# One DRAM accumulator, 16-bit index lines in pieces, and written-out loops in a two-layer graph network

**Profiler page.** One profiled execution on the slowest core, in us unless ns is written; L12 is line 12 of the kernel. 1 busy time (PEld: TensorE's weight loads), 2 busy tenths in 40 slices (PEclk: granted clock), 3 DMA queues, 4 the chain that ended last, 5 costly groups with the idle time before them and its releaser, 6 DMA issues. The chain is left out here.

```text
span 5833.5 us, 66154 instructions
## 1 busy us (share of the span) xinstructions
PE 4534.9 (78%) x16401; PEld 2350.2 (40%) x16402; DVE 3770.7 (65%) x9308; ACT 2111.6 (36%) x4527; POOL 3197.7 (55%) x2739
## 2 busy tenths in 40 slices
PE   6321189877776888889696689889888888889797
PEld 3100046522222444445464544444444444444453
DVE  6300022377777777777576477778777777877784
ACT  1000012222222332311232456666666666666411
POOL 0777500156665666640133177888878888878400
PEclk9755699888887888889797889999999999999898
DMA  3000031255555555530675778888888888888624
GB/s 141 30 12 15 17 135 47 75 168 172 169 172 141 162 164 167 167 102 24 233 247 191 246 207 209 204 209 206 209 203 206 198 208 213 207 212 199 153 90 143
DMA packets 373687, 914.42 MB, mean 157 GB/s; under 512 B 87655, under 2 KB 113622, under 8 KB 373161
## 3 DMA queue, kind: packets, MB, share of 16 engines
q0 software_dynamic: 219792, 675.73, 45.7%
q1 hardware_dynamic: 140687, 207.79, 10.7%
q10 hardware_dynamic: 12954, 27.93, 1.3%
HBM read 690.67 MB, written 221.00 MB: 156 GB/s over the span
## 5 line engine op out<-in xcount | busy, mean ns | idle before, releaser
L1988 POOL DMA_INDIRECT mid_acc<-m_out,m_il x416 | 773.5, 1859 | 156.0 <-issue 112.3
L724 POOL DMA_INDIRECT s_krow<-mid_att_rows,s_ix x440 | 415.8, 945 | 699.6 <-ACT s_ix L760 458.8
L950 PE MATMUL m_pm<-m_vrow,m_same 128*128 128x512 f32 x880 | 562.2, 729 | 140.3 <-DVE m_vrow L893 118.3
L2278 PE MATMUL m_pws<-m_w,m_hid 32*128 32x512 f32 x832 | 499.4, 681 | 201.5 <-DVE m_hid L2031 191.6
L1976 POOL DMA_INDIRECT m_drow<-mid_drow,m_ig x416 | 475.0, 1142 | 259.3 <-issue 120.1
L877 POOL DMA_INDIRECT m_vrow<-mid_att_rows,m_ix x440 | 464.6, 1056 | 238.9 <-issue 133.0
L798 PE MATMUL s_pq<-queries_q,s_same 128*128 x880 | 496.2, 704 | 117.7 <-DVE s_krow L738 53.7
L422 POOL DMA_INDIRECT mid_slots<-sort_rec,f_row x416 | 423.0, 1017 | 237.0 <-issue 135.7
L1976 POOL DMA_INDIRECT m_srow<-mid_srow,m_ig x416 | 467.3, 1123 | 126.8 <-issue 121.0
L2286 PE MATMUL m_pm<-m_msg,m_same 128*128 128x512 f32 x832 | 503.5, 689 | 42.2 <-issue 19.4
L2279 PE MATMUL m_pwf<-m_w,m_hid 32*128 32x512 f32 x832 | 499.5, 682 | 0.0
(11 more groups left out here) (379 smaller groups left out, 9228.7 us busy)
## 6 DMA issues: line engine op xcount, KB each, us to landing
e_line<-in_src_rows POOLq DMA_DIRECT2D x52, 512.0 KB
m_line<-in_src_rows SPq DMA_DIRECT2D x52, 512.0 KB
mid_att_rows<-f_rows SPq DMA_DIRECT2D x75, 256.0 KB
mid_ys<-e_y SPq DMA_DIRECT2D x57, 256.0 KB
g_q<-mid_qT SPq DMA_DIRECT2D x50, 256.0 KB
g_a<-mid_acc SPq DMA_DIRECT2D x50, 256.0 KB
keep_w<-in_w SPq DMA_DIRECT2D x16, 512.0 KB
s_krow<-mid_att_rows,s_ix POOLq DMA_INDIRECT x440
```

Of the source, the lines that this page charges most:

```text
L724: pool.indirect_dma_start(krow[:, k % SS, :], None, io["att_rows"][1], bass.IndirectOffsetOnAxis(ap=ix[:, k:k + 1], axis=0),).then_inc(s_g ...
L950: pe.matmul(pm[k % 4][:, 0:D], mine, vrow[:, k % SS, :], start=True, stop=True)
L1988: pool.indirect_dma_start(io["acc1"][k % NACC], bass.IndirectOffsetOnAxis(ap=il[:, k // EH, k % EH:k % EH + 1], axis=0), out[:, k % R, :], ...
L2278: pe.matmul(pws[k % 2][:], hid[0:HID, par, cols], w_2[0:HID, :], start=True, stop=True)
```

**Old kernel.**

| what | before |
|---|---|
| median of 3 runs | 5819.15 us (5803.09 to 5838.99) |
| the profiled execution's own time | 5835.28 us |
| its span | 5833.5 us |
| TensorE busy | 4534.9 us (78%) |
| VectorE busy | 3770.7 us (65%) |
| GpSimd busy | 3197.7 us (55%) |
| ScalarE busy | 2111.6 us (36%) |
| mean DMA rate | 157 GB/s |
| queue of GpSimd's indirect DMAs (software) | 675.73 MB, 45.7% of 16 engines' span |
| queue of SyncE's DMAs | 207.79 MB, 10.7% of 16 engines' span |

**Computes.**

```python
# layer 0: attention over the edges of a node
att = jnp.einsum('mhd,mhd->mh', Q[receivers], K[senders]) / np.sqrt(DK)
att = jnp.exp(att + 3.0 - att.max())
...
msg = att[..., None] * V[senders]
agg = jax.ops.segment_sum(msg, receivers, num_segments=N)
# layer 1: messages from rows of both ends, summed at one end
w = ssp(edge_attr @ W_f1) @ W_f2 * (ssp(s0 @ W_s1) @ W_s2)
...
edge_feat = merge_irreps(out0, out1)
out = jax.ops.segment_sum(edge_feat, edge_dst, num_segments=old_x.shape[0])
out = out + self_x
```

**Patch.**

`edges1` has one accumulator (`NACC` is 1), so a scatter waits for the previous tile's; `merge1` reads one, without the addition, and `clear_sums` clears only the spare rows. The lines of node numbers are 16-bit integers, in `edges1` in pieces of 4 tiles with 4 buffers (before: 8 tiles, 2 buffers), in `experts0` as before in pieces of 8. Attributes come in pieces of 4 tiles with 3 buffers, all gather and scatter indices in one load each, node rows and queries of the attention in halves, with two buffers for the rows. On VectorE the steps of that attention move to the end of a tile, the one of k = 15 to k = 14. `scores0` and `messages0` are written out in full, without the hardware loop, and GpSimd's `sem_inc(s_go, 1)` ahead of each gather goes.

```diff
-NACC = 2
+NACC = 1
 def clear_sums(act, s_z, zero, acc, width):
-    rows = acc[1].rearrange("(p r) w -> p (r w)", p=P)
-    for r in range(0, ACCR // P, 2):
-        act.dma_start(rows[:, r * width:(r + 2) * width], zero[:, 0:2 * width]).then_inc(s_z, 16)
     act.dma_start(acc[0][NP:ACCR, :], zero[:, 0:width]).then_inc(s_z, 16)
...
 # scores0 and messages0, on every engine
-                        pool.sem_inc(s_go, 1)
...
-                passes(pool, SN, body)
+                written_out(SN, body)
...
 # experts0
-        line, junk = s.sb("line", [P, 2, EH, P], I32), s.sb("junk", [P, 2, P])
+        line, junk = s.sb("line", [P, 2, EH, P], I16), s.sb("junk", [P, 2, P])
...
 # edges1
-        ig, il = s.sb("ig", [P, 2, 2, EH], I32), s.sb("il", [P, 2, EH], I32)
-        attr = s.sb("attr", [HID, 2, EH * P])
-        line = s.sb("line", [P, 2, EH, P], I32)
+        ig, il = s.sb("ig", [P, 2, ET], I32), s.sb("il", [P, ET], I32)
+        attr = s.sb("attr", [HID, GA, BW])
+        line = s.sb("line", [P, G, B, P], I16)
...
+                def line_in(g):
+                    need(sp, s_same, g - G + 1)
+                    mine = io["src_lines"][BW * g:BW * (g + 1)].partition_broadcast(P)
+                    sp.dma_start(line[:, g % G].rearrange("p t n -> p (t n)"), mine).then_inc(s_line[g % G], 16)
...
+                for g in range(groups + G):
+                    if g < groups:
+                        line_in(g)
+                        attr_in(g)
+                    n, k = g // G - 1, g % G
+                    if 0 <= n < NT and k < 2:
+                        node_in(n, k)
+                    n, k = (g - 6) // G - 1, (g - 6) % G
+                    if 0 <= n < NT and k < 2:
+                        queries_out(n, k)
...
                 def scatter(b, k):
                     t = EU * b + k
-                    if k % EH == 0:
-                        pool.wait_ge(s_il[k // EH], 16 * (b + 1))
                     pool.wait_ge(s_row, t + 1)
                     prev = k - NACC
                     need(pool, s_add[prev % R], 16 * (EU // R * b + prev // R + 1))
                     pool.indirect_dma_start(
-                        io["acc1"][k % NACC], bass.IndirectOffsetOnAxis(ap=il[:, k // EH, k % EH:k % EH + 1], axis=0),
+                        io["acc1"][k % NACC], bass.IndirectOffsetOnAxis(ap=il[:, t:t + 1], axis=0),
                         out[:, k % R, :], None, compute_op=ALU.add,
...
-                        mixer(b, k)
                         if there := at(b, k + PAIR):
                             pair(*there)
...
+                        mixer(b, k)
...
 # merge1
                         sp.dma_start(a0[:, j, :], io["acc1"][0][rows, :]).then_inc(s_in[j], 16)
-                        sp.dma_start(a1[:, j, :], io["acc1"][1][rows, :]).then_inc(s_in[j], 16)
...
-                def sum_edges(i, j):
-                    n = U * i + j
-                    vec.wait_ge(s_in[j], 48 * (i + 1))
-                    vec.tensor_tensor(a0[:, j, :], a0[:, j, :], a1[:, j, :], ALU.add).then_inc(s_agg, 1)
```

More of the change, by code:

```diff
@@ L7 @@
 I32 = mybir.dt.int32
+I16 = mybir.dt.int16
 BF16 = mybir.dt.bfloat16
@@ L164, in clear_sums @@
 def clear_sums(act, s_z, zero, acc, width):
-    rows = acc[1].rearrange("(p r) w -> p (r w)", p=P)
-    for r in range(0, ACCR // P, 2):
-        act.dma_start(rows[:, r * width:(r + 2) * width], zero[:, 0:2 * width]).then_inc(s_z, 16)
     act.dma_start(acc[0][NP:ACCR, :], zero[:, 0:width]).then_inc(s_z, 16)
-    return 16 * (ACCR // P // 2 + 1)
+    return 16
 def load_consts(nc, io, keep):
@@ L696, in scores0 @@
         s_const, s_neg = s.sem("constants"), s.sem("node_numbers")
-        s_go = s.sem("go")
         s_ix = [s.sem(f"indices{h}") for h in range(2)]
@@ L712, in body @@
                         sp.dma_start(line[:, j, :], lines[bass.ds(SQ * b + j, 1), :]).then_inc(s_line[j], 16)
-                passes(sp, SN, body)
+                written_out(SN, body)
             @block.gpsimd
@@ L750, in body @@
                             score(t - 1, (k - 1) % SB)
-                passes(vec, SN, body)
+                written_out(SN, body)
                 score(ST - 1, SB - 1)
@@ L779, in body @@
                             indices(b + 1, 0)
-                passes(act, SN, body)
+                written_out(SN, body)
             @block.tensor
@@ L810, in body @@
                         expand(b, j, node)
-                passes(pe, SN, body)
+                written_out(SN, body)
 def weights0(nc, io, keep):
@@ L1434, in _ @@
                 pool.memset(zero[:], 0.0).then_inc(s_zero, 1)
-                sources = io["src_rows"].rearrange("p t -> (p t)")
+                sources = io["src_lines"]
                 def lines(b):
@@ L1892, in edges1 @@
         W, half = s.sb("w_mix", [P, KC, 3 * D]), s.sb("half", [P, 2])
-        xT, q, key = s.sb("xT", [P, D]), s.sb("q", [P, D]), s.sb("key", [P, D])
+        G, GA, DH2 = 4, 3, D // 2
+        xT, q, key = s.sb("xT", [P, 2, D]), s.sb("q", [P, D]), s.sb("key", [P, D])
         val, kvs = s.sb("val", [P, KC, P + 1]), keep.kv
-        ig, il = s.sb("ig", [P, 2, 2, EH], I32), s.sb("il", [P, 2, EH], I32)
-        attr = s.sb("attr", [HID, 2, EH * P])
-        line = s.sb("line", [P, 2, EH, P], I32)
+        ig, il = s.sb("ig", [P, 2, ET], I32), s.sb("il", [P, ET], I32)
+        attr = s.sb("attr", [HID, GA, BW])
+        line = s.sb("line", [P, G, B, P], I16)
         srow, drow = s.sb("srow", [P, S, SW]), s.sb("drow", [P, SD, DW])
@@ L1907, in edges1 @@
         s_w, s_pre = s.sem("weights"), s.sem("prepared")
-        s_ig, s_il, s_line, s_attr = ([s.sem(f"{n}{h}") for h in range(2)] for n in ("gather_ix", "lead_ix", "line", "attributes"))
+        s_ig, s_il = s.sem("gather_ix"), s.sem("lead_ix")
+        s_line, s_attr = ([s.sem(f"{n}{g}") for g in range(r)] for n, r in (("line", G), ("attributes", GA)))
+        s_x = [s.sem(f"xT_in{k}") for k in range(2)]
         s_g = [s.sem(f"gathered{k}") for k in range(S)]
@@ L1913, in edges1 @@
             "steps", "same", "messages", "sums", "rows"))
-        s_mixw, s_x, s_half, s_qo = (s.sem(n) for n in ("mixer_weights", "xT_in", "half", "q_out"))
+        s_mixw, s_half, s_qo = (s.sem(n) for n in ("mixer_weights", "half", "q_out"))
         s_px, s_q, s_key, s_val, s_kvs, s_kv = (s.sem(n) for n in (
@@ new lines, in attr_in, with node_in, queries_out @@
+                def attr_in(g):
+                    need(sp, s_h, g - GA + 1)
+                    sp.dma_start(attr[:, g % GA, :], io["attr"][:, BW * g:BW * (g + 1)]).then_inc(s_attr[g % GA], 16)
+                def node_in(n, h):
+                    need(sp, s_px, PX * (n - 2) + 3)
+                    cols = slice(DH2 * h, DH2 * (h + 1))
+                    sp.dma_start(xT[:, n % 2, cols], io["xhT"][n][:, cols]).then_inc(s_x[n % 2], 16)
+                def queries_out(n, h):
+                    sp.wait_ge(s_q, n + 1)
+                    cols = slice(DH2 * h, DH2 * (h + 1))
+                    sp.dma_start(io["qT"][n][:, cols], q[:, cols]).then_inc(s_qo, 16)
@@ new lines, in _ @@
+                sp.dma_start(ig[:].rearrange("p k t -> p (k t)"), io["gather_ix"][:, :]).then_inc(s_ig, 16)
+                sp.dma_start(il[:], io["lead_ix1"][:, :]).then_inc(s_il, 16)
+                groups = ET // B
+                for g in range(groups + G):
[8 more added lines that the diff above has]
+                        queries_out(n, k)
@@ L1967, in _ @@
+                sp.wait_ge(s_qo, 32 * NT)
             @block.gpsimd
@@ L1970, in gather @@
                     t = EU * b + k
-                    if k % EH == 0:
-                        pool.wait_ge(s_ig[k // EH], 32 * (b + 1))
                     need(pool, s_msg, t - S + 1)
@@ L1977, in gather @@
                             row, None, table,
-                            bass.IndirectOffsetOnAxis(ap=ig[:, k // EH, n, k % EH:k % EH + 1], axis=0),
+                            bass.IndirectOffsetOnAxis(ap=ig[:, n, t:t + 1], axis=0),
                         ).then_inc(s_g[t % S], 16)
@@ L1998, in body @@
                             scatter(*there)
+                pool.wait_ge(s_ig, 16)
                 for k in range(GATHER):
                     gather(0, k)
+                pool.wait_ge(s_il, 16)
                 for b in range(EB):
@@ L2034, in equals @@
                     q = 4 * b + k // B
-                    vec.wait_ge(s_line[k // EH], 16 * (b + 1))
+                    vec.wait_ge(s_line[q % G], 16 * (q // G + 1))
                     need(vec, s_seg, B * (q - 1))
-                    vec.tensor_tensor(same[:, k // B % 2], line[:, k // EH, k % EH:k % EH + B, :],
+                    vec.tensor_tensor(same[:, k // B % 2], line[:, q % G],
                                       keep.src[:, bass.ds(B * q, B)].unsqueeze(2).broadcast_to([P, B, P]),
@@ L2075, in mixer @@
                         vec.wait_ge(s_px, PX * n + 1)
-                        need(vec, s_qo, 16 * n)
```

(35 more changed lines are left out.)

**Predicted.** It took the wait for the previous scatter's landing to bound the second message passing: +290 us there, -145 us from loops, merge and clearing, sum +145 us, so 5960 us, 8 times in 10 between 5790 and 6120 us.

**Effect.** Run time went up by 4.6%.

The kernel after takes 6104.96 us (median, 6092.01 to 6125.0) against 5840.89 us before (5803.09 to 5854.27): a ratio of 1.0461, 95% interval 1.0437 to 1.0484. The profiled execution spans 6120.3 us against 5833.5.

The account below looks back on a forecast made before the run.

Parts of the forecast that it names:

- The previous scatter's landing, no longer GpSimd's issues, sets the pace.: Second message passing: with one accumulator each scatter waits for the previous one's landing; the two gathers no longer set the pace.
- A tile takes 3.9 us of landing and 1.85 us of issue, 5.75 us, hence +290 us.: Second message passing: 5.5 to 6.0 us per tile instead of 5.05, taken as 5.75; 416 x 0.7 = +290 us.
- The way out that the prediction allowed: Second message passing keeps 5.1 us per tile, loops give back 150 us: 5650 us; faster by over 1% had 0.17.
- Smaller and fewer bytes of input shorten only the landing while a scatter waits for the one before.: Input DMAs: halved line bytes, smaller pieces and indices loaded once ease the queues but shorten only the landing; no size given.
- The loops give back 100 us.: First message passing's two stages without loops: a third of VectorE's some 154 and 144 us idle comes back, estimated -100 us.
- Clearing and addition give back 45 us.: Merge loses 25 loads and additions, and the clearing goes: together -45 us, an estimate.
- All three sums: The forecast's terms: +290 us second message passing, -100 us loops, -45 us merge and clearing.

**Why the prediction was right in its direction and too small.**

The main cause of the slower kernel is the wait of each adding scatter for the landing of the previous one, which one accumulator forces. A tile takes 5.96 us instead of 5.05, and this makes the stage of the second message passing 377 us longer. With two accumulators put back the kernel fell from 6105 to 5653 us; with these kept, and only the wait set to the previous scatter, it was back at 6121 us. One accumulator alone in the kernel before made it 401 us slower. So the wait is shown to be the cause; having one place for the sums, apart from the wait, cost nothing that shows.

The prediction said 5960 us, 2.4% slower than the median it started from; the measured change is 4.6%. Its steps:

- *The previous scatter's landing, no longer GpSimd's issues, sets the pace.* Held. After the change GpSimd stood still 683 us ahead of its scatters, before it 156 us.
- *A tile takes 3.9 us of landing and 1.85 us of issue, 5.75 us, hence +290 us.* This step failed in size: the landing was put too short. From the end of one scatter's issue to the start of the next passed 4.27 us in the mean, and the issue took 1.69: 5.96 us, and the stage grew by 377 us. The 3.9 came from two scatters at the end of the stage, where no gathers and no line loads shared the DMA engines. They were low even for such a place: behind its last gather the kernel after averages 4.04 us over 13 scatters, and other kernels with the same wait up to 4.14, which is 0.14 to 0.24 us more. In the flow the median is 4.11 us, and every fourth time is longer, 4.65 in the mean. Without the later line loads the mean over all tiles fell to 4.16 us, so these make about 0.11 of the missing 0.37; what neither accounts for, some 0.02 to 0.12 us, stays open. It was luck that the issue had been put 0.16 us too long, which hid part of the miss. The way out that the prediction allowed, that a scatter alone in flight lands about 0.6 us sooner, did not come: in no kernel with this wait was that mean under 4.04 us.
- *Smaller and fewer bytes of input shorten only the landing while a scatter waits for the one before.* Held, though the forecast gave it no term. With one accumulator in both, the pieces and 16-bit lines brought the time from a scatter's issue to the next one from 4.40 to 4.27 us and the stage from 2588 to 2536 us; with two accumulators in both, from 2159 to 2051 us, where GpSimd's three issues per tile, 4.79 us, became the pace. So of 108 us that these parts can give, the wait let through 52.
- *The loops give back 100 us.* Too much: 74 us between the two traces, 67 us with the loops written out alone. A third of VectorE's idle time was a guess; a quarter came, and a semaphore increment ahead of each gather went with the loops, so what their ends alone cost is not shown.
- *Clearing and addition give back 45 us.* Too much: the stages with the clearing got 22 us shorter, and merge with all behind it 3 us. With the accumulator alone changed these were 14 and 2 us, so part of the 22 came from elsewhere, such as the 16-bit lines there.

All three sums missed to the same side: 87 + 26 + 20 us, with 9 us of the first stages, which the change does not touch and which differ by up to 31 us between the runs, make up the 142 us between the forecast sum of +145 and the 287 us between the traces.

The Trainium skill, "Perfetto Trace Analysis", section "DMA Instruction — SWDGE (GPSIMD)", says that such an instruction ends in the profile when its descriptors are written, not when the data have moved. The trace agrees: the issue shows 1.62 us, and the next scatter could start only 4.11 us after its end, both at the median.

The Trainium skill, "DMA: Bandwidth & Descriptors", section "Anatomy of one DMA — SWDGE (gpsimd) path", fits a DMA as 2.0 us plus its bytes over 436 GB/s; for the 262,144 bytes of a scatter that is 2.6 us, an estimate. The adding scatters here took 4.04 us at the end of the stage, counted from the end of the issue to the next start, and the measurement decides. The Trainium skill, "DMA: Bandwidth & Descriptors", section "SWDGE vs HWDGE vs iDMA", says that a DMA engine takes turns between its queues; that leaving out line loads on another queue shortened the landings by 0.11 us in the mean fits it, though no run shows the turns themselves.

The same page, the Trainium skill's "DMA: Bandwidth & Descriptors", section "Rules for kernel authors", says that an adding DMA reads its target and writes it later with nothing held in between, so that the earlier one's semaphore has to be waited for; no run here shows it.

**What to carry to other kernels.**

A chain of adding scatters that each wait for the previous one runs at the time of issue plus landing, here 1.7 + 4.3 us a tile, although the gathers run ten tiles ahead; two places by turns hide the landing behind the other issues, and clearing and adding up the second cost 16 to 21 us in the stages concerned. Read a landing where the chain will run, with its neighbours' transfers in flight, and take the mean, for the long ones count. Split a change before judging it: written-out loops and the new input pieces, without the single accumulator, brought the kernel from 5827 to 5653 us, and the saved accumulator turned that into 6105.

**What the runs showed of the hardware.**

The granted clock was lower where the scatters waited. In the window from 3400 to 5300 us, all of it in the second message passing, it was 0.94 in the kernel before and 0.96 in the changed kernel with two accumulators put back; with only the wait of that kernel set to the previous scatter it was 0.88. The rows stand in this order (us of the window; busy us of TensorE, its weight loads, VectorE, ScalarE and GpSimd, each with its instructions; clock, DMA share, GB/s). A mean below 1 is a mixture of 2.4 and 1.2 GHz; TensorE was busy for 1679.37, 1748.29 and 1586.91 us of the 1900. So the wait on GpSimd also lowered TensorE's clock: by that one line the mean of the products with the hidden weights rose from 657 to 712 ns, as the two rows behind show. The two do not move strictly together: the kernel before with one accumulator alone had 0.87 and 702 ns. Whether the lower clock cost time was not tried; TensorE, too, stood waiting in this stage.

```profile
3400.00:5300.00 1900.00, 1679.37 (x6856) 820.69 (x6854) 1495.52 (x4740) 1211.40 (x2626) 1536.25 (x1116) 0.94 0.86 206
```
```profile
3400.00:5300.00 1900.00, 1748.29 (x7216) 849.54 (x7214) 1587.42 (x5023) 1264.90 (x2776) 1498.54 (x1167) 0.96 0.90 208
```
```profile
3400.00:5300.00 1900.00, 1586.91 (x5925) 768.66 (x5924) 1293.25 (x4074) 1036.71 (x2259) 1204.66 (x958) 0.88 0.76 172
```
```profile
L2280 PE MATMUL m_pws<-m_w,m_hid 32*128 32x512 f32 x832 | 479.8, 657 | 46.0 <-DVE m_hid L2033 25.2
```
```profile
L2280 PE MATMUL m_pws<-m_w,m_hid 32*128 32x512 f32 x832 | 523.4, 712 | 188.2 <-DVE m_hid L2033 152.6
```
